# A recommender kernel: the bias laid out in one load, a fourth buffer in the place of spent weights, folds ended three tiles behind

### What is the reference?

```python
e = stack([tbl_f[ids[:, f]] for f in range(39)], axis=1)        # (1024, 39, 16)

def layer(x0, xk, W, b):                                        # S = 128 maps
    return relu(einsum('bhd,bmd,shm->bsd', xk, x0, W) + b[None, :, None])

x1 = layer(e, e, W1, b1)
x2 = layer(e, x1, W2, b2)
z = concatenate([x1.sum(-1), x2.sum(-1)], axis=-1)
h = relu(concatenate([z, dense_ctx], 1) @ W_top1 + b_top1)
h = relu(h @ W_top2 + b_top2)
y = h @ W_top3
```

### What was edited?

The bias is no longer read three times from one row of 128 numbers with a broadcast: it is laid out in DRAM for 128 partitions and three buffers and comes in one load, which is issued in group 1's turn, after the third load of the weights, instead of ahead of group 1's turn. The raw layer 2 weights, once split, are the fourth buffer of scaled blocks; ScalarE copies the bias into it at tile 3. VectorE ends the folds of tiles 4 to 10 three tiles behind instead of two, and does two folds in tile 13, after which it is two behind as before. Row sums follow one tile later.

```diff
+CATCH_UP = 14
...
-        SMALL = 16 * BUFFERS
+        SMALL = 16
...
+        def block_of(t):
+
+            if t % (BUFFERS + 1) == BUFFERS:
+                return w2_raw[:, 0:BLOCKS * S].rearrange("p (b s) -> p b s", s=S)
+            return scaled[:, t % (BUFFERS + 1), :, :]
...
-            for n in range(BUFFERS):
-                sp.dma_start(scaled[:, n, AB, :], a["b2"].to_broadcast([P, S])).then_inc(small_in, 16)
             for g in range(1, NGR):
                 n = gathers[g] * D
                 sp.wait_ge(gathered[g], 16 * gathers[g])
...
                 if g == 1:
                     w2_load(2)
+                    sp.dma_start(scaled[:, :, AB, :], a["b2"]).then_inc(small_in, 16)
                 sp.wait_ge(circle_out[g], 16 * J)
...
-                    if q == SUM_AFTER and t >= 3:
-                        sum_rows(t - 3)
+                    if q == SUM_AFTER and t >= 4:
+                        sum_rows(t - 4)
...
+            sum_rows(NT - 4)
             sum_rows(NT - 3)
             sum_rows(NT - 2)
...
-                    if t >= BUFFERS:
-                        act.wait_ge(folded, t - BUFFERS + 1)
+                    if t == BUFFERS:
+                        act.wait_ge(w2_split, NQ)
+                        act.wait_ge(small_in, SMALL)
+                        act.activation(block_of(t)[:, AB, :], scaled[:, 0, AB, :], ACT.Copy)
+                    elif t > BUFFERS:
+                        act.wait_ge(folded, t - BUFFERS)
...
-                    if t >= BY_DVE + 2 and v == 1:
+                    if v == 1 and t >= BY_DVE + 3:
+                        fold_added(t - 3 if t < CATCH_UP else t - 2)
+                    elif t == CATCH_UP - 1 and v == 2:
                         fold_added(t - 2)
...
-        "b2": np.ascontiguousarray(inputs["L0_rec_b2"]).reshape(1, S),
+        "b2": np.tile(np.asarray(inputs["L0_rec_b2"]).reshape(1, 1, S), (P, BUFFERS, 1)),
```

More of the change, by code:

```diff
@@ L317, in add_in_flight @@
             def add_in_flight(t, first, other, n, done):
-                pool.dma_start(scaled[:, t % BUFFERS, first:first + n, :], scaled[:, t % BUFFERS, other:other + n, :],
+                pool.dma_start(block_of(t)[:, first:first + n, :], block_of(t)[:, other:other + n, :],
                                accum_op=ALU.add).then_inc(done, 16)
@@ L424, in sum_last_banks @@
                     pe.wait_ge(act_scaled, NA * t + 4 + n)
-                    mm = pe.matmul(last_bank, ident, scaled[:, t % BUFFERS, 12 + 4 * n:16 + 4 * n, :].rearrange("p b s -> p (b s)"),
+                    mm = pe.matmul(last_bank, ident, block_of(t)[:, 12 + 4 * n:16 + 4 * n, :].rearrange("p b s -> p (b s)"),
                                    start=(n == 0), stop=(n == 3))
@@ L495, in scale @@
                         act.wait_ge(x0_copied, g + 1)
-                    if t >= BUFFERS:
-                        act.wait_ge(folded, t - BUFFERS + 1)
+                    if t == BUFFERS:
[4 more added lines that the diff above has]
+                        act.wait_ge(folded, t - BUFFERS)
                 act.wait_ge(y_for_act, NA * t + n + 1)
                 for k, m in enumerate(fields(q)):
-                    ins = act.activation(scaled[:, t % BUFFERS, MB * n + k, :], y_bank[:, q % RING, k * S:(k + 1) * S],
+                    ins = act.activation(block_of(t)[:, MB * n + k, :], y_bank[:, q % RING, k * S:(k + 1) * S],
                                          ACT.Copy, scale=x0[:, g % 2, u * M + m:u * M + m + 1])
@@ L556, in macs @@
                     m = MB * q + n
-                    mine = scaled[:, t % BUFFERS, MB * v + n, :]
+                    mine = block_of(t)[:, MB * v + n, :]
                     ins = dve.scalar_tensor_tensor(out=mine, in0=y_bank[:, q % RING, n * S:(n + 1) * S],
@@ L563, in add_blocks @@
             def add_blocks(t, first, other, n):
-                mine = scaled[:, t % BUFFERS, first:first + n, :]
-                return dve.tensor_tensor(mine, mine, scaled[:, t % BUFFERS, other:other + n, :], ALU.add)
+                mine = block_of(t)[:, first:first + n, :]
+                return dve.tensor_tensor(mine, mine, block_of(t)[:, other:other + n, :], ALU.add)
             def fold_added(t):
@@ L607, in fold_last @@
                         dve.wait_ge(last_summed, 1)
-                        mine = scaled[:, t % BUFFERS, 0:wide, :].rearrange("p b s -> p (b s)")
+                        mine = block_of(t)[:, 0:wide, :].rearrange("p b s -> p (b s)")
                         dve.tensor_tensor(mine, last_bank, mine, ALU.add).then_inc(fold_step, 1)
@@ L618, in to_map @@
                     dve.wait_ge(p2_summed, t - 3)
-                dve.tensor_scalar(x2[:, t % 4, :], scaled[:, t % BUFFERS, 0, :], 0.0, None, ALU.max).then_inc(folded, 1)
+                dve.tensor_scalar(x2[:, t % 4, :], block_of(t)[:, 0, :], 0.0, None, ALU.max).then_inc(folded, 1)
             def copy_x0(g):
```

### What did one profiled run look like?

One profiled execution on the slowest core, in us unless ns is written; L12 is line 12 of the kernel. 1 busy time (PEld: TensorE's weight loads), 2 busy tenths in 40 slices (PEclk: granted clock), 3 DMA queues, 4 the chain that ended last, 5 costly groups with the idle time before them and its releaser, 6 DMA issues.

```text
span 200.3 us, 2515 instructions; the slowest of 8 cores (196.0 to 200.3 us)
## 1 busy us (share of the span) xinstructions
PE 169.4 (85%) x709; PEld 129.5 (65%) x709; DVE 131.7 (66%) x341; ACT 132.1 (66%) x462; POOL 72.5 (36%) x70
## 2 busy tenths in 40 slices
PE   0969790039979999899998949998999998999996
PEld 0748560027867678587786737776787776888464
DVE  0134770216589999998468286759888387898952
ACT  4003580522778768978799735899887899999102
POOL 3785186003777888870311011302111121330000
PEclk9996996556999999999999996999999999999999
DMA  5439325928931582499689929577575755759000
GB/s 90 128 81 309 60 26 94 177 67 188 221 86 29 100 176 32 76 174 160 116 155 214 182 45 186 101 133 137 103 151 99 143 106 105 153 97 174 0 0 0
DMA packets 13381, 23.41 MB, mean 117 GB/s; under 512 B 2756, under 2 KB 9907, under 8 KB 13112
## 3 DMA queue, kind: packets, MB, share of 16 engines
q0 software_dynamic: 4432, 11.35, 31.3%
q1 hardware_dynamic: 8936, 11.91, 27.3%
HBM read 11.67 MB, written 0.57 MB: 61 GB/s over the span
## 4 chain that ended last, share of the span: by engine, by line
PE 45%; DVE 19%; issue 17%; DMA 13%; SPq 3%; ACT 2%; DVEq 0%; POOLq 0%
PE y_bank L414 11%; PE y_bank L416 10%; PE y_bank L415 10%; DMA scaled<-scaled 9%; DVE scaled L566 8%; PE x_bank L390 8%; DVE scaled L558 7%; DMA near<-circle 4%; DVE pairs L233 3%; PE y_bank L425 2%; ACT scaled L500 1%; PE y_bank L481 1%; PE y_bank L432 1%; DMA circle<-emb 1%; SPq L271 1%
## 5 line engine op out<-in xcount | busy, mean ns | idle before, releaser
L500 ACT ACTIVATE scaled<-y_bank,x 128x128 f32<-128x128 f32 x432 | 118.4, 398 | 29.8 <-PE y_bank L416 23.7
L414 PE MATMUL y_bank<-w_high,x_low 128*128 128x512 f32 (+1 forms) x160 | 75.3, 471 | 8.1 <-DVE scaled L558 5.5
L558 DVE SCALAR_TENSOR_TENSOR scaled<-y_bank,x,scaled 128x128 f32<-128x128 f32 x192 | 53.6, 342 | 28.2 <-PE y_bank L416 25.3
L310 POOL DMA_INDIRECT emb<-in_table,idx x44 | 53.8, 1223 | 31.2 <-PE y_bank L416 16.6
L416 PE MATMUL y_bank<-w_high,x_high 128*128 128x512 f32 (+1 forms) x160 | 62.9, 393 | 0.0
L415 PE MATMUL y_bank<-w_low,x_high 128*128 128x512 f32 (+1 forms) x160 | 62.7, 392 | 0.0
L566 DVE TENSOR_TENSOR scaled<-scaled 128x768 f32<-128x768 f32 (+4 forms) x78 | 45.2, 579 | 6.0 <-DMA scaled<-scaled 4.1
L319 POOL DMA_DIRECT2D scaled<-scaled x21 | 18.2, 882 | 74.2 <-DMA scaled<-scaled 42.6
L414 PEld LDWEIGHTS y_bank<-w_high,x_low 128*128 128x128 f32 x160 | 30.8, 193 | 21.2 <-DVE scaled L558 9.1
L390 PE MATMUL x_bank<-pairs,w_parts 117*128 117x384 f32 (+3 forms) x84 | 32.3, 479 | 13.4 <-DVE pairs L233 13.4
L415 PEld LDWEIGHTS y_bank<-w_low,x_high 128*128 128x128 f32 x160 | 30.9, 193 | 8.3 <-issue 0.3
(11 more groups left out here) (53 smaller groups left out, 68.1 us busy)
## 6 DMA issues: line engine op xcount, KB each, us to landing
scaled<-scaled POOLq DMA_DIRECT2D x21, 512.0 KB, 4.7
pairs<-circle SPq DMA_DIRECT2D x8, 409.5 KB
w_raw<-in_w SPq DMA_DIRECT2D x2, 1024.0 KB
pairs<-circle SPq DMA_DIRECT2D x4, 351.0 KB
wt<-in_W_top SPq DMA_DIRECT2D x2, 512.0 KB
w_parts<-in_w SPq DMA_DIRECT2D x1, 819.0 KB
emb<-in_table,idx POOLq DMA_INDIRECT x44
near<-circle SPq DMA_DIRECT2D x12, 58.5 KB
```

The lines of the kernel that those rows point to most:

```text
L310: pool.indirect_dma_start(emb[:, n * D:(n + 1) * D], None, a["table"], bass.IndirectOffsetOnAxis(ap=idx[:, n:n + 1].bitcast(U32), axis=0)) ...
L414: pe.matmul(dst, low, w2_high[:, cols], start=True, stop=False)
L500: ins = act.activation(scaled[:, t % BUFFERS, MB * n + k, :], y_bank[:, q % RING, k * S:(k + 1) * S], ACT.Copy, scale=x0[:, g % 2, u * M + ...
L558: ins = dve.scalar_tensor_tensor(out=mine, in0=y_bank[:, q % RING, n * S:(n + 1) * S], scalar=x0[:, g % 2, u * M + m:u * M + m + 1], in1=mine,
```

### How fast was the old version?

| | us |
|---|---|
| time, median of 3 runs (lowest to highest) | 203.33 (203.09 to 204.11) |
| profiled execution: its own time | 202.45 |
| span of its slowest core (all eight: 196.0 to 200.3) | 200.3 |
| TensorE busy | 169.4 |
| VectorE busy | 131.7 |
| ScalarE busy | 132.1 |
| GpSimd busy | 72.5 |
| last gather of group 1: issued from, to | 17.76 to 18.76 |
| TensorE idle for group 1's pairs | 13.4 |
| TensorE busy, 112 to 122, the eight cores in order | 8.06, 10.00, 7.11, 7.29, 8.73, 7.63, 7.79, 7.09 |

### What happened to the run time?

Run time went down by 4.7%.

The changed kernel takes 0.9528 of the time of the kernel before, 95% interval 0.9379 to 0.9678: with 203.21 us before, about 193.6 us. The profiled execution took 194.43 us, the median core's span went from 198.3 to 189.6 us, the slowest core's from 200.3 to 192.4 us (all from one profiled execution of each kernel).

A forecast was written before the change was run, and what follows sets the result against it. It took idle time on the slowest core as the loss: the start's wait for group 1's pairs and one late accumulating transfer. 203.3 - 7 - 2.5 + 0.8 = 194.6, rounded to 194.5 us; range 191 to 199.

The forecast's parts named there:

- The start as the larger term: TensorE idles 13.4 us for group 1's pairs; gathers landing at 22 instead of 30.17 us save about 7 us.
- The 1.3 us set aside for the bias load ahead of the loads of pairs: In group 1's turn, the laid out load costs about 0.5 us of issue and 0.8 us of transfer.
- The feared drip of the laid out load: Ahead of the pairs loads it still drips at 79 ns a packet, delaying pairs up to 10 us; about 205 us; slower: 0.02.
- The gathers' packets wait behind the bias's: From 21 to 30 us, group 1's gather packets wait on the engines carrying the broadcast bias loads' 384 packets.
- the three-engine picture: At the start, three broadcast bias loads drip over about three engines at 79 ns a packet, 10 us a load.
- The place of the load: Taking the bias loads out of the 21 to 30 us stretch, with the layout, gives the start's 7 us.
- The late transfer and the fold: One late accumulating transfer stalls VectorE 4.12, ScalarE 3.03 and TensorE 2.71 us; removing the stall counted as 2.5 us.
- A buffer more and a fold one tile later outlast the wait: At the late accumulating transfer, both together outlast VectorE's 4.12 us wait; gain counted as 2.5 us.
- The price of the catching up: Tile 13's two folds, 2.43 us more on VectorE, and one more row sum at the end cost 0.3 us.
- mostly in its slack: Tile 13's second fold, 2.43 us more on VectorE, falls mostly in time VectorE has to spare.
- Group 2's exchange: After the earlier start, group 2's exchange is needed earlier and may cost 0.5 us.

The follow-up runs named there:

- the fold part alone: The changed kernel with the bias as before: three broadcast loads in the old place, later folds and fourth buffer kept; 198.02 to 200.47 us, median 198.61 us.

### Why was the prediction right, and where it was not?

**The main cause.** About two thirds of the gain is the start (6.1 of the 8.7 us of the median core). Three broadcast loads of the bias read one row of 512 B 384 times; their packets took 8.3 to 9.4 us and the gathers of group 1 were complete only at 29.5 to 30.8 us. Laid out, they take 1.1 to 2.9 us and the gathers are complete at 21.1 to 23.7 us; TensorE's wait for the group's pairs falls from 11 to 14 us to 3 to 8 us and tile 0 ends 6.1 us earlier. It is shown in both directions: with the bias laid out and nothing else changed the gathers were complete at 21.6 to 24.0 us and tile 0 ended at 39.7 us instead of 46.7 us; with the folds changed but the bias loads as before the gathers were complete at 29.3 to 30.3 us and tile 0 ended at 45.9 us.

**The start as the larger term** was right. It was forecast at 7 us and measured 6.1 us at the end of tile 0. The size was off at the landing of the gathers: 22 us was forecast, and they were complete at 21.8 us on the slowest core, but at 23.1 us on the median one (30.2 us before). The 1.3 us set aside for the bias load ahead of the loads of pairs fit: from the gathers to the first product of group 1 on VectorE it took 12.8 us instead of 11.6 us. The feared drip of the laid out load did not come; its packets took 1.1 to 2.9 us.

**The gathers' packets wait behind the bias's** was right in its effect and wrong in its picture. The effect: in five kernels that read all of the bias in the old place, the gathers were complete 0.4 to 1.1 us after the last bias packet, on every core. The picture: the forecast read 21.5% of 16 engines' time as three loads that each drip through one engine at 79 ns a packet, 10 us a load. That step failed. A single such load put back cost nothing (0.9530 of the time before, as against 0.9528 without it; 128 packets in 1.1 to 2.6 us), one load of 384 packets from the row was as slow as three (8.2 to 10.0 us), and three loads from three copies of the row took 2.0 to 6.8 us. So what slows the packets is the many reads of one row and not a load that has one engine; why they slow down is not shown. A share of 16 engines cannot tell three busy engines from 16 that are each busy a fifth of the time. The Trainium skill, page "DMA: Bandwidth & Descriptors", section "Why a DMA increments its semaphore by 16 and not by 1", says that a DMA takes the largest number of engines, up to 16, that divides the slowest dimension of both sides, so 16 for 128 partitions. By that rule the three-engine picture was not possible. The traces fit it but do not prove it: up to 17 packets of the single broadcast load were in flight at once, yet up to 21 of the laid out load, which is more than there are engines.

**The place of the load** was credited with half of the mechanism, "takes these loads out of this stretch". By itself it harms: with the three broadcast loads moved and not laid out, tile 0 ended 3.0 us later than before and the kernel took 206.0 to 207.0 us, because the loads of pairs then stood behind the slow packets and one took 7.49 us to be issued. Laid out but not moved, tile 0 ended at 39.7 us; laid out and moved, without the fold part, at 39.5 us. The feared case, slow packets ahead of the pairs loads, is real, and only the layout keeps it away.

**The late transfer and the fold** was forecast at 2.5 us. Tiles 7 and 8 gave 5.2 us on the median core (1.0 and 4.2 us); with what the catching up below takes back, 4.1 us are left from the end of tile 3 to the end of tile 15 (106.9 to 102.8 us). Against the kernels with the old folds on another chip, where fewer cores had the long stall, it was 2.7 to 3.3 us. Two things were left out of the size. In tile 7 VectorE was already behind, so that TensorE lost 1.0 us there; with no fold in tile 6 that is gone (9.92 to 8.91 us). On the slowest core of the kernel before:

```profile
107.60 0.50 PE L414 MATMUL y_bank<-w_high,x_low 128*128 128x512 f32 x1 [0.75 <-DVE scaled L558]
```

And after the wait of tile 8 TensorE ran for a part of the time at the lower level of its clock (1.2 instead of 2.4 GHz). In the kernel before, the five cores whose mean granted clock from 112 to 122 us was 0.83 to 0.93 took 13.0 to 13.7 us for tile 8, the three that had 1.00 took 8.9 to 11.1 us. Core 2, before and after the change:

```profile
112.00:122.00 10.00, 7.11 (x25) 5.22 (x24) 6.12 (x15) 5.45 (x21) 1.74 (x2) 0.83 0.59 113
```

```profile
112.00:122.00 10.00, 10.00 (x46) 7.84 (x45) 6.49 (x21) 8.55 (x31) 2.33 (x3) 1.00 0.79 150
```

The columns are the stretch, its length, and busy time with instructions of TensorE, its weight loads, VectorE, ScalarE and GpSimd, then the granted clock, the DMA share and GB/s.

**A buffer more and a fold one tile later outlast the wait** was right as a pair. The buffer does nothing by itself for this stall: with four buffers and folds two behind, ScalarE no longer waited, but VectorE still stood 4.57 us before the late transfer, in its own order, TensorE waited 3.17 us for the bank of PSUM that VectorE had not yet read, and tile 8 still took 13.24 us. That kernel took 194.7 to 196.8 us, where one with the later folds took 193.3 to 194.3 us on the same chip (0.9616 and 0.9530 of the time before; the intervals of the ratios overlap, so it is the tiles that decide).

**The price of the catching up** was forecast at 0.3 us. Tile 14, which follows the two folds, takes 8.16 us instead of 7.04 us, so it is 1.1 us; the one row sum more at the end costs 0.2 us. The 2.43 us of VectorE's work that the forecast named are 2.20 us of additions, which its rows showed, and 0.23 us of the write behind them, which they did not. It was not "mostly in its slack". On the slowest core VectorE runs from 162.59 to 168.6 us without a gap and TensorE waits for it before its next bank:

```profile
163.62 2.20 DVE L577 TENSOR_TENSOR w_raw<-w_raw 128x768 f32<-128x768 f32 x4
165.86 0.23 DVE L630 TENSOR_SCALAR x<-w_raw 128x128 f32<-128x128 f32 x1
166.00 0.55 DVE L645 TENSOR_REDUCE p<-x_full 128x24 f32<-128x384 f32 x1
166.46 2.15 DVE L569 SCALAR_TENSOR_TENSOR scaled<-y_bank,x,scaled 128x128 f32<-128x128 f32 x8
```

```profile
167.63 0.50 PE L420 MATMUL y_bank<-w_high,x_low 128*128 128x512 f32 x1 [0.85 <-DVE scaled L569]
```

**Group 2's exchange**, allowed 0.5 us, takes 0.8 us on the mean core (tiles 1 to 3 took 30.1 us before and 30.9 us after), and that unevenly: 34.3 us on the core that had ended tile 0 first, at 36.8 us, and 33.6 us on the slowest core. Forecast and measured time, 194.5 and 193.6 us, lie nearer to each other than their terms do, since an overrated start and an underrated catching up stand against an underrated fold; that is luck, and 0.9 us is also less than the interval of the ratio leaves open.

### What carries over to other kernels?

Read a small constant for all partitions from a laid out copy, not by many broadcasts of one row, when anything that matters is in flight: here 384 reads of the row held up the gathers and 128 did not, the layout decided, and moving the slow loads only chose their victim. An engine that works in order and stands before a late transfer holds everything that it would have freed; a further buffer helped here only when that engine's own wait was moved too. The work that was put off has to be placed where that engine has real slack, not only where it has the time on average.

### What did the runs show of the hardware?

- 384 packets of 512 B that read one row came at 22 to 24 ns each in the kernel before (8.3 to 9.4 us in all, three loads), and at 21 to 26 ns in one load (8.2 to 10.0 us); 128 such packets in one load took 1.1 to 2.6 us, which is 8 to 21 ns each. Why the pace is not the same for fewer packets stays open.
- The gathers' packets hardly moved meanwhile. On the slowest core of the kernel before, the queues from 24 to 28 us, and then from 28 to 30 us, when the last bias packets were through:

```profile
q1 hardware_dynamic: 173, 0.08, 24.8%
q0 software_dynamic: 4, 0.00, 0.1%
```

```profile
q0 software_dynamic: 183, 0.04, 24.0%
q1 hardware_dynamic: 57, 0.02, 7.8%
```

- In some executions VectorE of one or two cores idled 5.0 to 7.3 us before group 0's pairs, where it is mostly 2.4 to 4.0 us; the records name no releaser on the core ("remote"). On the slowest core after the change it was 6.21 us, and the pairs started at 20.17 us, though both inputs were there by about 16.2 us. The exchange of group 2 was then issued at 40.4 us, on the other cores at 35.5 to 37.9 us. With the layout alone one core idled 7.29 us and was the slowest, with 201.1 us. It was seen with the old bias loads too (4.99 us, with the fold part alone), is not explained here, and is part of what is left of the slowest core's time:

```profile
20.17 1.82 DVE L240 TENSOR_TENSOR pairs<-y_bank,near 117x768 f32<-117x768 f32 x2 [6.21 <-remote]
```
